# Mixture-of-experts block: expert rows sent to their tokens' rows by an indirect write, and a last stage of plain transfers

## The chip, the cores and the metric

The kernel runs on one core of a Trainium2 chip. Its time is that of one launch on the device, in microseconds (us), taken as the median of several runs. Below, PE is TensorE, DVE is VectorE, ACT is ScalarE, POOL is GpSimd and SP is SyncE. Each of them works through a list of instructions of its own, in order; they meet only at semaphores. DMAs are issued by SP, ACT or POOL and carried by 16 shared DMA engines.

## What is computed

One transformer layer in fp32 on 4 sequences of 1024 tokens with 512 columns: modulated layer norm, causal attention with 16 heads, a gated residual, and then a mixture of 16 experts of which each token takes two. The second half, where the change lies:

```python
h = _layernorm(x) * (1 + cb) + sb
gate_scores = sigmoid(h @ Wg.T + balance_bias)
topk_scores, topk_idx = top_k(gate_scores, 2)
topk_scores = topk_scores / (topk_scores.sum(-1, keepdims=True) + 1e-06)
hid = silu(einsum('td,edh->teh', h, W1))            # 512 -> 256, per expert
out = einsum('teh,te,ehd->td', hid, combine, W2)    # 256 -> 512, weighted sum of the two experts
x = x + gb * out
```

## The kernel before

The 4096 tokens are 32 tiles of 128 (`TT`). The program has four parts, one after the other, each in a block at whose end all engines meet.

**Attention** (the first three quarters of the time) ends with `x1_dram`, the residual after attention by tile, and `h2_dram`, the normalized rows that the experts read. The change does not touch it.

**Routing** (L1072 to L1208). DVE finds each token's two experts and weights, counts the tokens of each expert, and gives every pair of token and choice a row in a list that is sorted by expert; each expert's part is filled up to a multiple of 128. So the list falls into `SLOTS` = 80 slots of 128 rows, and a slot has one expert (`expert_of`). `slot_of` keeps, for each token, the two rows of the list that are its own. In a loop over the 32 tiles (L1193) DVE and POOL build selection matrices, and PE multiplies them into `tok_ps`: for each row of the list the number of its token. L1208 copies this to `tokens`. Meanwhile all weights, `w1_sb` and `w2_sb`, are loaded.

**Experts** (L1250 to L1369): one step a slot, in a loop that is unrolled by four. The engines work at different ages of a slot:

- POOL copies the slot's 128 token numbers to a fixed place (`idx`, L1258), waits for that copy (L1259), and issues an indirect DMA (L1260) that gathers these rows of `h2_dram` into one of four buffers `xg`. For slot s it first waits until PE has transposed slot s-4, whose buffer it takes (L1257).
- PE transposes `xg` (L1274), multiplies the slot before by W1 (L1285), and the one before that by W2 in six fp32r products (L1297).
- ACT copies the transposed rows (L1313), rounds W2 to fp32r (`w2_hi`, L1320), and applies silu (L1324) and rounds the result (L1326).
- DVE copies W1 of the slot's expert (`w1_now`, L1341), forms the rest of W2 (`w2_lo`, L1346) and of the hidden rows (`hid_lo`, L1349), and copies the result out of PSUM into one of four buffers `y_sb` (L1356), after the write that last used this buffer has landed (`y_out`).
- SP writes each `y_sb` to `y_dram`, in list order, 128 rows together (L1367).

`wait_apart` (L157) puts a wait and an increment of a spare semaphore on the engine as an instruction of their own. The whole POOL step before:

```python
wait_apart(pool, xt_ps_r, s - 3)
nc.gpsimd.tensor_copy(idx[:, k:k + 1], tokens[:, ds(s, 1)]).then_inc(idx_ready, 1)
wait_apart(pool, idx_ready, s + 1)
pool.indirect_dma_start(out=xg[:, k, :], ..., in_=h2_dram, ...).then_inc(xg_in[k], 16)
```

**Last stage** (L1380 to L1425): a tile at a time, with four buffers of each kind. POOL gathers the two expert rows of each token out of `y_dram` by `slot_of`, two indirect DMAs a tile (L1387); SP loads the tile of `x1_dram` (L1397); DVE does four operations of 128x512: row a times its weight (L1414), plus row b times its weight (L1418), times `gb` (L1421), plus the residual (L1425); ACT issues the write of `out` (L1403). The buffers lie in the place of W1, which is no longer needed; so in the trace they have the name `w_sb`.

Of the kernel before, what the change touches and what calls it, by code (L numbers as in the profile page):

```python
# [19 lines left out]
P = 128  # L20
# [118 lines left out]
def adaln_block(nc, x, w_qkv_t, w_o_t, wg_t, bal, w1, w2, c_t, w_mod, ident, masks, rope, k_ones,  # L139
# [13 lines left out]
    with ctx:  # L153
# [856 lines left out]
        y_dram = nc.dram_tensor("y_dram", [SLOTS * P, D], f32, kind="Internal").ap()  # L1010

        with ExitStack() as part:
# [9 lines left out]
            slot_of = sb("slot_of", [P, TT, 2], i32)  # L1022
            weight = sb("weight", [P, TT, 2])
            expert_of = sb("expert_of", [1, SLOTS], i32)
            tokens = sb("tokens", [P, SLOTS], i32)
# [9 lines left out]
            with ExitStack() as inner:  # L1035
# [6 lines left out]
                ids = tmp("ids", [P, TT])  # L1042
# [29 lines left out]
                with nc.Block() as block:  # L1072
# [54 lines left out]
                    def _(dve):  # L1127
# [64 lines left out]
                        v.engine_nop().then_inc(pos_ready, 1)  # L1192
                        for t in range(TT):  # L1193
                            if t >= 4:
                                dve.wait_ge(ids_ps, t - 3)
                            v.tensor_tensor(sel_row[:, t % 4, 0, :], count[:, :], row_f[:, t, 0:1].to_broadcast([P, P]),
                                            ALU.is_equal).then_inc(tile_selected, 1)

                            for k in range(2):
                                v.tensor_scalar(sel_tile[:, t % 4, k, :], count_s, tile_f[:, t, k:k + 1], ids[:, t:t + 1],  # L1200
                                                ALU.is_equal, ALU.mult).then_inc(tile_selected, 1)
# [10 lines left out]
            idx = sb("idx", [P, 4], i32)  # L1212
# [9 lines left out]
            idx_ready = sem("idx_ready")  # L1222
# [6 lines left out]
            with ExitStack() as inner:  # L1229
# [20 lines left out]
                with nc.Block() as block:  # L1250
                    @block.gpsimd
                    def _(pool):
                        def body(s, k, ages):
                            if 0 in ages:

                                if 3 in ages:
                                    wait_apart(pool, xt_ps_r, s - 3)  # L1257
                                nc.gpsimd.tensor_copy(idx[:, k:k + 1], tokens[:, ds(s, 1)]).then_inc(idx_ready, 1)  # L1258
                                wait_apart(pool, idx_ready, s + 1)  # L1259
                                pool.indirect_dma_start(  # L1260
                                    out=xg[:, k, :], out_offset=None, in_=h2_dram,
                                    in_offset=bass.IndirectOffsetOnAxis(ap=idx[:, k:k + 1], axis=0))\
                                    .then_inc(xg_in[k], 16)
                        steps(pool, body)
# [66 lines left out]
                    def _(dve):  # L1331
# [3 lines left out]
                        def body(s, k, ages):  # L1335
# [16 lines left out]
                            if 2 in ages:  # L1352
                                dve.wait_ge(y_ps_r, s - 1)

                                dve.wait_ge(y_out[(k + 2) % 4], PRIMED + 4 * (s - 2 - (k + 2) % 4))
                                nc.vector.tensor_copy(y_sb[:, (k + 2) % 4, :], yo_ps[:, k % 2, :])\  # L1356
                                    .then_inc(y_read, 1)
                        steps(dve, body)

                    @block.sync  # L1360
                    def _(sp):
                        for k in range(4):
                            sp.sem_inc(y_out[k], PRIMED)
                        with sp.Fori(0, SLOTS // 4) as i:
                            for k in range(4):
                                sp.wait_ge(y_read, PRIMED + i * 4 + k + 1)
                                sp.dma_start(y_dram[ds((i * 4 + k) * P, P), :], y_sb[:, k, :]).then_inc(y_out[k], 16)  # L1367
                        for k in range(4):
                            sp.wait_ge(y_out[k], PRIMED + 16 * (SLOTS // 4))  # L1369


            w1_space = w1_sb[:, :, :, :].rearrange("p e c f -> p (e c f)").rearrange("p (k t d) -> p k t d", k=8, d=D)
            ya, yb, xr, res = (w1_space[:, k, :, :] for k in range(4))
            yab_in = [[sem(f"y{n}_in{k}") for k in range(4)] for n in "ab"]
            xr_in = [sem(f"xr_in{k}") for k in range(4)]
            out_s = [sem(f"out_s{k}") for k in range(4)]
            m_a, m_b, m_g, m_x = sem("m_a"), sem("m_b"), sem("m_g"), sem("m_x")
            out_tiles = out.rearrange("b (t p) d -> (b t) p d", p=P)

            with nc.Block() as block:  # L1380
                @block.gpsimd
                def _(pool):
                    for t in range(TT):
                        for n, dst in enumerate((ya, yb)):
                            if t >= 4:
                                pool.wait_ge(m_b, t - 3)
                            pool.indirect_dma_start(  # L1387
                                out=dst[:, t % 4, :], out_offset=None, in_=y_dram,
                                in_offset=bass.IndirectOffsetOnAxis(ap=slot_of[:, t, n:n + 1], axis=0))\
                                .then_inc(yab_in[n][t % 4], 16)  # L1390

                @block.sync
                def _(sp):
                    for t in range(TT):
                        if t >= 4:
                            sp.wait_ge(m_x, t - 3)
                        sp.dma_start(xr[:, t % 4, :], x1_dram[t, :, :]).then_inc(xr_in[t % 4], 16)  # L1397

                @block.scalar
                def _(act):  # L1400
                    for t in range(TT):
                        act.wait_ge(m_x, t + 1)
                        act.dma_start(out_tiles[t, :, :], res[:, t % 4, :]).then_inc(out_s[t % 4], 16)  # L1403
                    for k in range(4):
                        act.wait_ge(out_s[k], 16 * (TT // 4))

                @block.vector
                def _(dve):
                    for t in range(TT):
                        k = t % 4  # L1410
                        dve.wait_ge(yab_in[0][k], 16 * (t // 4 + 1))
                        if t >= 4:
                            dve.wait_ge(out_s[k], 16 * (t // 4))
                        nc.vector.tensor_scalar(res[:, k, :], ya[:, k, :], weight[:, t, 0:1], None, ALU.mult)\  # L1414
                            .then_inc(m_a, 1)
                        dve.wait_ge(yab_in[1][k], 16 * (t // 4 + 1))
                        dve.wait_ge(m_a, t + 1)  # L1417
                        nc.vector.scalar_tensor_tensor(out=res[:, k, :], in0=yb[:, k, :], scalar=weight[:, t, 1:2],  # L1418
                                                       in1=res[:, k, :], op0=ALU.mult, op1=ALU.add).then_inc(m_b, 1)
                        dve.wait_ge(m_b, t + 1)  # L1420
                        nc.vector.tensor_tensor(res[:, k, :], res[:, k, :], gb_b[:, t // NT, :], ALU.mult)\  # L1421
                            .then_inc(m_g, 1)
                        dve.wait_ge(m_g, t + 1)
                        dve.wait_ge(xr_in[k], 16 * (t // 4 + 1))
                        nc.vector.tensor_tensor(res[:, k, :], res[:, k, :], xr[:, k, :], ALU.add).then_inc(m_x, 1)  # L1425


def _constants(np):
# [14 lines left out]
    tok_ids = np.ascontiguousarray(np.arange(TT * P, dtype=np.float32).reshape(TT, P).T)  # L1443
# [35 lines left out]
```

## Time and profile before

| | us |
|---|---|
| median of 3 runs (1788.75 to 1792.32) | 1788.76 |
| the profiled execution's own time | 1794.68 |
| its span, first to last instruction | 1792.9 |
| attention, until about | 1332 |
| routing, about | 1332 to 1394 |
| experts, first index copy to the end of the last `y_sb` copy | 1394.07 to 1692.92 |
| last stage, first DMA issue to the end | 1695.57 to 1792.9 |

The stages are read from the timeline. The profiled execution took 5.92 us more than the median, and its time is 1.78 us above its span. PE is busy for 84% of the span, DVE for 74%, ACT for 41%, POOL for 40%; these are averages over stages that have different limits. A row of the timeline gives an instruction's start and duration, and in brackets how long its engine had been idle and who ended that. A busy POOL row of an indirect DMA is the time that POOL takes to issue it, not the transfer.

### The profile page before, as it was taken

The page shows a single profiled execution, that of the slowest core. Times are in us where ns is not written, and L with a number is a line of the kernel's source. Part 1 is how long each engine was busy: PE and PEld are TensorE (multiplying, and loading weights), DVE is VectorE, ACT ScalarE, POOL GpSimd, SP SyncE. Part 2 cuts the span into 40 slices and gives each one's busy share as a digit, 9 for nine tenths or more (in the row PEclk, how much of TensorE's full clock was granted, in tenths as well). Part 3 has the DMA queues.
Part 4 walks back from the last instruction along what each step waited for, and adds up shares of the span by engine and source line. Part 5 has one row for each costly group of instructions (what it writes and reads, how often), then busy time and mean ns, then how long its engine had stood idle before and what let it go on. Part 6 is the DMA issues. An engine that isn't in the chain of part 4 may idle for free. (4 is left out here: it accounts for less than half of the span.)

```text
span 1792.9 us, 29315 instructions
## 1 busy us (share of the span) xinstructions
PE 1513.2 (84%) x9300; PEld 1060.5 (59%) x9300; DVE 1330.9 (74%) x2591; ACT 736.6 (41%) x1191; POOL 711.3 (40%) x708
## 2 busy tenths in 40 slices
PE   5379999899999879999988999999856899999700
PEld 0256665556566556656655565665425799999600
DVE  5377778877777987677797767777648677777698
ACT  1024455433445434344543334546410566666400
POOL 3122444443435434333543423355414433333275
PEclk9699999989999988999998999999975899999955
DMA  7654334524244443423445342423237344444499
GB/s 273 210 157 147 117 93 140 147 91 159 86 130 126 114 158 96 155 84 123 136 121 156 100 146 84 128 85 95 77 145 315 119 145 146 146 142 146 138 363 341
DMA packets 133473, 263.55 MB, mean 147 GB/s; under 512 B 15960, under 2 KB 69720, under 8 KB 132336
## 3 DMA queue, kind: packets, MB, share of 16 engines
q1 hardware_dynamic: 112368, 189.76, 33.1%
q0 software_dynamic: 11808, 40.90, 7.1%
q10 hardware_dynamic: 9184, 31.46, 4.4%
q8 instruction: 61, 1.00, 0.2%
q14 instruction: 52, 0.43, 0.1%
HBM read 176.03 MB, written 86.03 MB: 146 GB/s over the span
## 5 line engine op out<-in xcount | busy, mean ns | idle before, releaser
L767 DVE TENSOR_REDUCE neg_max<-ring 128x1 f32<-128x512 f32 (+3 forms) x768 | 405.3, 550 | 49.6 <-PE ring L537 34.0
L664 ACT ACTIVATE probs<-ring 128x1024 f32<-128x1024 f32 (+3 forms) x384 | 310.8, 811 | 235.0 <-PE ring L567 173.4
L532 PE MATMUL ring<-stack_t 96*128 96x512 f32 (+3 forms) x768 | 301.7, 415 | 10.8 <-DVE parts L834 10.8
L993 POOL TENSOR_TENSOR rope_a<-rope_a,rope_b 128x256 f32<-128x256 f32 x128 | 127.4, 995 | 395.4 <-DVE rope_b L853 395.4
L509 PE MATMUL ring<-w_parts,h_hi 128*128 128x384 f32 x1024 | 278.2, 353 | 1.6 <-DVE h_lo L827 1.5
L562 PE MATMUL ring<-stack_t 128*128 128x512 f32 (+3 forms) x768 | 253.2, 397 | 7.9 <-ACT probs L664 3.6
L978 POOL TENSOR_TENSOR prob_sum<-prob_sum,probs 128x1024 f32<-128x1024 f32 (+3 forms) x128 | 232.7, 1818 | 25.7 <-ACT probs L664 24.5
L532 PEld LDWEIGHTS ring<-stack_t 96*128 96x128 f32 x768 | 147.7, 197 | 157.6 <-issue 66.6
L509 PEld LDWEIGHTS ring<-w_parts,h_hi 128*128 128x128 f32 x1024 | 184.7, 196 | 2.6 <-DVE h_lo L827 2.5
L509 PE MATMUL ring<-w_parts,h_lo 128*128 128x384 f32 x512 | 174.8, 341 | 0.0
L583 PE MATMUL y_ps<-probs,v_tok 128*32 128x512 f32 (+3 forms) x1536 | 170.0, 516 | 2.3 <-ACT probs L664 2.3
L1285 PE MATMUL up_ps<-xg_t,w_now 128*128 128x128 f32 x1280 | 157.7, 277 | 0.0
L562 PEld LDWEIGHTS ring<-stack_t 128*128 128x128 f32 x768 | 145.4, 200 | 20.0 <-issue 11.9
L848 DVE TENSOR_TENSOR rope_a<-ring,trig 128x256 f32<-128x256 f32 x128 | 54.0, 422 | 135.9 <-ACT v_tok L680 135.9
L1285 PEld LDWEIGHTS up_ps<-xg_t,w_now 128*128 128x128 f32 x1280 | 151.0, 194 | 0.1
L680 ACT COPY v_tok<-ring 128x128 f32<-128x128 f32 x128 | 34.1, 266 | 276.9 <-PE ring L509 276.9
L1346 DVE TENSOR_TENSOR w_lo<-w_sb,w_hi 128x1024 fp32r<-128x1024 f32 x80 | 98.0, 1225 | 61.3 <-ACT w_hi L1320 61.2
L876 DVE TENSOR_TENSOR prob_sum<-prob_sum,probs 128x1024 f32<-128x1024 f32 (+3 forms) x128 | 121.6, 950 | 3.8 <-ACT probs L664 3.8
L606 PE MATMUL ring<-w_out,y_t 128*128 128x512 f32 x256 | 117.8, 604 | 5.9 <-DVE y_t L793 5.9
L537 PE MATMUL ring<-masks_b,ident_b 128*128 128x128 bf16 x512 | 121.1, 237 | 0.0
L567 PE MATMUL ring<-masks_b,ident_b 128*128 128x128 bf16 x512 | 115.8, 232 | 0.0
L1260 POOL DMA_INDIRECT xg<-h_dram,idx x80 | 82.4, 1030 | 64.3 <-POOL idx L1258 61.4
(155 smaller groups left out, 2488.2 us busy)
## 6 DMA issues: line engine op xcount, KB each, us to landing
stack_t<-stack_dram SPq DMA_DIRECT2D x384, 128.0 KB, 3.0
stack_dram<-parts SPq DMA_DIRECT2D x64, 512.0 KB, 2.7
w_parts<-w_dram SPq DMA_DIRECT2D x32, 768.0 KB, 7.0
y_dram<-y_sb SPq DMA_DIRECT2D x80, 256.0 KB, 2.0
x_in<-x SPq DMA_DIRECT2D x32, 256.0 KB, 3.4
x<-x SPq DMA_DIRECT2D x32, 256.0 KB, 3.3
x_dram<-x SPq DMA_DIRECT2D x32, 256.0 KB, 2.9
h_dram<-h SPq DMA_DIRECT2D x32, 256.0 KB, 2.0
```

What stands on the lines that cost most here:

```text
L509: mm = nc.tensor.matmul(ring[:, BANK[use], 0:384], lhs[:, c, cols], rhs[:, c, :], start=(k == 0), stop=(k == len(products) - 1))
L532: mm = nc.tensor.matmul(ring[:, BANK[use], 0:width], stack_t[0:MROW, i % 2, 0, h, qt * P:qt * P + P], stack_t[0:MROW, i % 2, 1, h, kc * 51 ...
L537: mm = nc.tensor.matmul(ring[:, BANK[use], width - P:width], ident_b[:, :], masks_b[:, 0, :], start=False, stop=True)
L562: mm = nc.tensor.matmul(ring[:, bank, q0:QC], stack_t[:, i % 2, 1, h, kt * P:kt * P + P], stack_t[:, i % 2, 0, h, qc * QC + q0:(qc + 1) * QC],
L583: mm = nc.tensor.matmul(y_ps[DH * h:DH * h + DH, q0:QC], v_tok[:, i % 2, kt, h, :], probs[:, (step - 1 + h // 2) % PROBS, h % 2, q0:QC], s ...
L606: mm = nc.tensor.matmul(ring[:, BANK[use], :], y_t[:, g, t * P:t * P + P], w_out[:, g, :], start=(g == 0), stop=(g == G - 1))
L664: nc.scalar.activation(probs[:, step % PROBS, :, q0:QC], ring[:, bank:bank + 2, q0:QC], ACT.Exp)\
L767: nc.vector.tensor_reduce(neg_max[:, which, t, h:h + 1], ring[:, BANK[use], 0:width], AX.X, ALU.max, negate=True).then_inc(s_max, 1)
L876: nc.vector.tensor_tensor(total[:, :, q0:QC], then[:, :, q0:QC], now[:, :, q0:QC], ALU.add)\
L978: nc.gpsimd.tensor_tensor(total[:, :, q0:QC], then[:, :, q0:QC], now[:, :, q0:QC], ALU.add)\
L993: nc.gpsimd.tensor_tensor(rope_a[:, t % 2, :], rope_a[:, t % 2, :], rope_b[:, :], ALU.add)\
L1285: mm = nc.tensor.matmul(up_ps[:, j, f * P:f * P + P], w1_now[:, j, c, f * P:f * P + P], xg_t[:, j, c, :], start=(c == 0), stop=(c == C - 1))
```

## The change

`y_dram` gets rows of its own for each token: row 2·token + choice, and behind these 8192 rows one spare row for each row of the list, where padding goes. Routing builds the table `rows_of` from the same products as before: plane 0 is the row of `y_dram` for each row of the list, plane 1 the token to gather. In the experts' loop POOL now does two things a slot: `fetch(s)` is the gather as before, and `send(s-6)` is an indirect write of the finished `y_sb` to its tokens' rows. SP no longer writes `y_dram`; it loads the first 12 residual tiles there, two for every eight slots. DVE's copy into `y_sb` waits for a new semaphore `y_free`, which POOL raises at the start of `send`, after the write that last used the buffer. In the last stage a tile's 256 rows lie together: SP loads them in one plain DMA of 512 KB, 4 KB for each token, into one of eight buffers, and the residual for tiles 12 to 31. ACT does the multiplication of the second row by its weight, DVE the other three operations, and the result is written from the buffer itself.

The diff, cut to what bears on the order of work:

```diff
-        y_dram = nc.dram_tensor("y_dram", [SLOTS * P, D], f32, kind="Internal").ap()
+        y_dram = nc.dram_tensor("y_dram", [2 * TT * P + SLOTS * P, D], f32, kind="Internal").ap()
...
+                        for k in range(2):
+                            last = v.scalar_tensor_tensor(out=carried[:, :, k], in0=ids[:, 0:TT], scalar=float(k),
+                                                          in1=slot_f[:, :, k], op0=ALU.add, op1=ALU.subtract)
+                        done(last)
...
-                        v.tensor_copy(tokens[:, :], tok_ps[:, :]).then_inc(r_last, 1)
+                        done(v.tensor_tensor(rows_of[:, 0, :], tok_ps[:, :], ids[:, TT:TT + SLOTS], ALU.add))
+                        done(v.tensor_scalar_min(rows_of[:, 1, :], rows_of[:, 0, :], 2 * TT * P - 1))
+                        v.tensor_scalar(rows_of[:, 1, :], rows_of[:, 1, :], 1, None, ALU.arith_shift_right).then_inc(r_last, 1)
...
+                        def fetch(s, k, again):
+                            if again:
+                                wait_apart(pool, xt_ps_r, s - 3)
+                            nc.gpsimd.tensor_copy(idx[:, 1, k:k + 1], rows_of[:, 1, ds(s, 1)]).then_inc(idx_ready, 1)
+                            wait_apart(pool, idx_ready, s + 1)
+                            pool.indirect_dma_start(
+                                out=xg[:, k, :], out_offset=None, in_=h2_dram,
+                                in_offset=bass.IndirectOffsetOnAxis(ap=idx[:, 1, k:k + 1], axis=0)).then_inc(xg_in[k], 16)
+
+                        def send(s, k, again):
+                            if again:
+                                wait_apart(pool, y_out[k], 4 * (s - k))
+                            pool.sem_inc(y_free, 1)
+                            nc.gpsimd.tensor_copy(idx[:, 0, k:k + 1], rows_of[:, 0, ds(s, 1)]).then_inc(to_ready, 1)
+                            wait_apart(pool, y_read, PRIMED + s + 1)
+                            wait_apart(pool, to_ready, s + 1)
+                            pool.indirect_dma_start(
+                                out=y_dram, out_offset=bass.IndirectOffsetOnAxis(ap=idx[:, 0, k:k + 1], axis=0),
+                                in_=y_sb[:, k, :], in_offset=None).then_inc(y_out[k], 16)
+
+                        LAG = 6
...
+                        with pool.Fori(3, SLOTS // 4) as i:
+                            s0 = pool.snap(i * 4)
+                            for k in range(4):
+                                fetch(s0 + k, k, True)
+                                send(s0 + (k - LAG), (k - LAG) % 4, True)
...
-                                dve.wait_ge(y_out[(k + 2) % 4], PRIMED + 4 * (s - 2 - (k + 2) % 4))
+                                dve.wait_ge(y_free, s - 1)
...
-                                sp.dma_start(y_dram[ds((i * 4 + k) * P, P), :], y_sb[:, k, :]).then_inc(y_out[k], 16)
+                        for t in range(EARLY):
+                            if t % 2 == 0:
+                                sp.wait_ge(y_read, PRIMED + 4 * (t // 2 + 1))
+                            sp.dma_start(x_early[:, t, :], x1_dram[t, :, :]).then_inc(early_in, 16)
...
+                        if t >= DEPTH:
+                            sp.wait_ge(out_s[k], 16 * (t // DEPTH))
+                        sp.dma_start(y_pair[:, k, :, :],
+                                     y_dram[2 * P * t:2 * P * t + 2 * P, :].rearrange("(p n) d -> p n d", n=2)).then_inc(y_in[k], 16)
+                        if t >= EARLY:
+                            sp.dma_start(x_late[:, t - EARLY, :], x1_dram[t, :, :]).then_inc(late_in[k], 16)
...
+                            nc.scalar.activation(y_pair[:, k, 1, :], y_pair[:, k, 1, :], ACT.Copy, scale=weight[:, t, 1:2])\
+                                .then_inc(m_b, 1)
...
-                        nc.vector.tensor_scalar(res[:, k, :], ya[:, k, :], weight[:, t, 0:1], None, ALU.mult)\
-                            .then_inc(m_a, 1)
```

How the change stands in the engines' lists, at two places. (The lines of the changed kernel have numbers of their own.) First POOL in the experts' loop, one of its four unrolled slots before; rows L159 and those named ISA are register arithmetic for a wait's value or an address:

```order
L1258 ISA [waits xt_ps_r]
L1258 COPY idx<-tokens 128x1
L159 REGISTER_ALU
L1260 DMA xg<-h_dram,idx 128x512 [waits idx_ready]
L159 REGISTER_ALU
```

And one slot of the changed kernel's loop:

```order
L1266 ISA [waits xt_ps_r]
L1266 COPY idx<-rows_of 128x1
L159 REGISTER_ALU
L1268 DMA xg<-h_dram,idx 128x512 [waits idx_ready]
L159 ISA
L1276 ISA [waits y_out2]
L1276 COPY idx<-rows_of 128x1
L159 REGISTER_ALU
L159 REGISTER_ALU [waits y_read]
L1279 DMA y_dram<-y_sb,idx 18432x512 [waits to_ready]
```

POOL's list holds two index copies and two indirect DMAs a slot where it held one of each, and the second DMA stands behind a wait for DVE's copy into `y_sb`.

Second, DVE in the experts' loop of the changed kernel, from one slot's W1 copy to the copy into `y_sb`; before, that last copy (L1356) waited for `y_out2`, the landing of SP's write, in the place of `y_free`:

```order
L1373 ISA [waits up_r]
L1373 COPY w_now<-w_sb 128x1024
L1375 ISA
L1375 TENSOR_LOAD expert_of
L1375 ISA x2
L1378 ISA [waits w2_hi_r]
L1378 TENSOR_TENSOR w_lo<-w_sb,w_hi 128x1024
L1381 TENSOR_TENSOR hid_lo<-hid,hid_hi 128x256 [waits hid_hi_r]
L1388 COPY y_sb<-yo_ps 128x512 [waits y_free,y_ps_r]
```

DVE's order is the same as before; what moved is who lets its last copy go, now POOL.

## Rows read from the trace of the kernel before

**Rows 1.** Busy by stretch: length, PE, PEld, DVE, ACT, POOL, clock, DMA share, GB/s

```profile
1425.00:1550.00 125.00, 125.00 (x899) 114.22 (x898) 97.57 (x139) 83.21 (x139) 41.62 (x69) 1.00 0.44 145
...
1703.00:1766.00 63.00, 0.00 (x0) 0.00 (x0) 58.25 (x92) 0.00 (x0) 48.98 (x47) 0.50 0.99 369
```

**Rows 2.** Timeline of POOL in the experts' loop, settled: start, us, what

```profile
1543.52 0.18 POOL L1258 COPY idx<-tokens 128x1 int32 x1 [1.68 <-PE xt_ps L1274]
1544.49 1.14 POOL L1260 DMA_INDIRECT xg<-h_dram,idx  x1 [0.79 <-POOL idx L1258]
1547.13 0.18 POOL L1258 COPY idx<-tokens 128x1 int32 x1 [1.51 <-PE xt_ps L1274]
```

**Rows 3.** Timeline of DVE in the experts' loop, settled, one slot

```profile
1546.83 0.68 DVE L1356 COPY y_sb<-yo_ps 128x512 f32<-128x512 f32 x1
1547.45 0.69 DVE L1341 COPY w_now<-w_sb 128x1024 f32 x1
1548.84 1.23 DVE L1346 TENSOR_TENSOR w_lo<-w_sb,w_hi 128x1024 fp32r<-128x1024 f32 x1 [0.69 <-ACT w_hi L1320]
1549.98 0.42 DVE L1349 TENSOR_TENSOR hid_lo<-hid,hid_hi 128x256 fp32r<-128x256 f32 x1
```

**Rows 4.** Timeline of POOL in the experts' first slots, before it waits for PE

```profile
1401.50 0.96 POOL L1260 DMA_INDIRECT xg<-h_dram,idx  x1 [0.79 <-POOL idx L1258]
1402.46 0.19 POOL L1258 COPY idx<-tokens 128x1 int32 x1
1403.44 0.97 POOL L1260 DMA_INDIRECT xg<-h_dram,idx  x1 [0.79 <-POOL idx L1258]
1404.42 1.01 POOL L1258 COPY idx<-tokens 128x1 int32 x1
...
1408.63 1.34 POOL L1260 DMA_INDIRECT xg<-h_dram,idx  x1 [0.79 <-POOL idx L1258]
...
1411.49 2.02 POOL L1260 DMA_INDIRECT xg<-h_dram,idx  x1 [0.79 <-POOL idx L1258]
```

**Rows 5.** Timeline of DVE in the same first slots

```profile
1404.16 1.23 DVE L1346 TENSOR_TENSOR w_lo<-w_sb,w_hi 128x1024 fp32r<-128x1024 f32 x1 [7.42 <-ACT w_hi L1320]
...
1407.11 0.69 DVE L1341 COPY w_now<-w_sb 128x1024 f32 x1 [0.32 <-issue]
1407.90 1.23 DVE L1346 TENSOR_TENSOR w_lo<-w_sb,w_hi 128x1024 fp32r<-128x1024 f32 x1
```

**Rows 6.** Timeline of DVE in routing: a small operation on 64 columns

```profile
1364.25 0.22 DVE L1190 SCALAR_TENSOR_TENSOR row_f<-tile_f,slot_f 128x64 f32<-128x64 f32 x1
```

**Rows 7.** DMA issues: count, KB each, median us from issue to landing

```profile
y_dram<-y_sb SPq DMA_DIRECT2D x80, 256.0 KB, 2.0
...
xg<-h_dram,idx POOLq DMA_INDIRECT x80, 3.4
```

**Rows 8.** DMA queues of POOL, SP, ACT, 1695 to 1793: packets, MB, share

```profile
q0 software_dynamic: 5120, 16.78, 45.6%
q1 hardware_dynamic: 4608, 8.39, 24.7%
q10 hardware_dynamic: 4608, 8.39, 22.3%
```

**Rows 9.** Timeline of DVE: end of the experts, first and last tiles after

```profile
1692.23 0.69 DVE L1356 COPY y_sb<-yo_ps 128x512 f32<-128x512 f32 x1 [0.97 <-PE yo_ps L1297]
1702.17 0.49 DVE L1414 TENSOR_SCALAR w_sb<-w_sb,weight 128x512 f32<-128x512 f32 x1 [9.25 <-DMA w_sb<-y_dram,slot_of]
...
1785.44 0.75 DVE L1418 SCALAR_TENSOR_TENSOR w_sb<-w_sb,weight 128x512 f32<-128x512 f32 x1
...
1787.56 0.48 DVE L1414 TENSOR_SCALAR w_sb<-w_sb,weight 128x512 f32<-128x512 f32 x1
1788.14 0.75 DVE L1418 SCALAR_TENSOR_TENSOR w_sb<-w_sb,weight 128x512 f32<-128x512 f32 x1
...
1789.65 0.69 DVE L1425 TENSOR_TENSOR w_sb<-w_sb 128x512 f32<-128x512 f32 x1
```

More of the change, by code:

```diff
@@ L1041, in adaln_block @@
                 count_e, count_s = count[:, 0:E], count[:, 0:SLOTS]
-                ids = tmp("ids", [P, TT])
+                slot_of = tmp("slot_of", [P, TT, 2], i32)
+                ids = tmp("ids", [P, TT + SLOTS])
+                carried = tmp("carried", [P, TT, 2])
                 sel_row = tmp("sel_row", [P, 4, 2, P])
@@ L1220, in adaln_block @@
             y_sb = sb("y_sb", [P, 4, D])
-            idx_ready = sem("idx_ready")
+            idx_ready, to_ready, y_free = sem("idx_ready"), sem("to_ready"), sem("y_free")
             xg_in = [sem(f"xg_in{k}") for k in range(4)]
@@ L1252, in _ @@
                     def _(pool):
[L1253 to L1263, printed above, removed]
@@ new lines, in _ @@
+                        LAG = 6
+                        for s in range(12):
+                            fetch(s, s % 4, s >= 4)
+                            if s >= LAG:
+                                send(s - LAG, (s - LAG) % 4, s >= LAG + 4)
+                        with pool.Fori(3, SLOTS // 4) as i:
[3 more added lines that the diff above has]
+                                send(s0 + (k - LAG), (k - LAG) % 4, True)
@@ L1266, in _ @@
+                        for s in range(SLOTS - LAG, SLOTS):
+                            send(s, s % 4, True)
+                        for k in range(4):
+                            pool.wait_ge(y_out[k], 16 * (SLOTS // 4))
                     @block.tensor
@@ L1361, in _ @@
                     def _(sp):
[L1362 to L1366, printed above, removed]
-                                sp.dma_start(y_dram[ds((i * 4 + k) * P, P), :], y_sb[:, k, :]).then_inc(y_out[k], 16)
-                        for k in range(4):
-                            sp.wait_ge(y_out[k], PRIMED + 16 * (SLOTS // 4))
@@ new lines, in _ @@
+                        sp.wait_ge(early_in, 16 * EARLY)
+            DEPTH = 8
+            y_pair = w1_sb[:, :, :, :].rearrange("p e c f -> p (e c f)").rearrange("p (t k d) -> p t k d", t=2 * DEPTH, d=D)
+            x_late = w2_sb[:, :, :, :].rearrange("p e f d -> p (e f) d")
+            y_in = [sem(f"y_in{k}") for k in range(DEPTH)]
+            late_in = [sem(f"late_in{k}") for k in range(DEPTH)]
+            out_s = [sem(f"out_s{k}") for k in range(DEPTH)]
+            m_b, m_w, m_g, m_x = sem("m_b"), sem("m_w"), sem("m_g"), sem("m_x")
@@ L1378, in adaln_block @@
             out_tiles = out.rearrange("b (t p) d -> (b t) p d", p=P)
             with nc.Block() as block:
[L1381 to L1390, printed above, removed]
```

62 lines of the change are left out of this document (30 added, 32 removed).

## The prediction, made before the changed kernel ran

> **What bounds the kernel now.** I first read busy time by stretch, to see what each stage is limited by. In the experts' stage PE is busy for all of 125.00 us at a granted clock of 1.00, that is 2.4 GHz; POOL for 41.62 us; the DMA engines have 0.44 of their time taken [rows 1]. In the last stage DVE is busy 58.25 of 63.00 us and POOL 48.98, but the DMA share is 0.99 at 369 GB/s [rows 1]. So PE sets the pace of the experts, and the last stage has three near limits, of which the DMA engines are the tightest.
>
> Then I read POOL's timeline in the experts' stage. From one index copy to the next it takes 3.61 us (1543.52 to 1547.13), and POOL idles 1.5 to 1.7 of them, waiting for PE's transposes [rows 2]. What is not idle is a chain that can't overlap with itself: copy 0.18, then 0.79 until the DMA that needs the copy starts, then 0.96 to 1.14 for the DMA. The first slots, where POOL does not wait for PE, confirm that: from DMA start to DMA start 1401.50 to 1403.44, 1.94 us [rows 4].
>
> Last I laid POOL's and DVE's first slots side by side, to see how POOL's instructions grow. The copy at 1404.42 took 1.01 and ended 0.04 after DVE's `w_lo`, which ran until 1405.39 [rows 4, 5]. The DMA at 1408.63 took 1.34 and ended at 1409.97, 0.84 after the `w_lo` that had started at 1407.90 [rows 4, 5]. But the DMA at 1403.44 took 0.97 although a `w_lo` started at 1404.16, within it [rows 4, 5]. So a POOL instruction that starts while DVE runs `w_lo` or the W1 copy is held to that one's end; one that has started is not.
>
> The Trainium skill says of this (SBUF — State Buffer, "Who interferes with whom") that DVE and GpSimd share a pair of ports as an exclusive lock, taken by a DVE copy in a two-port mode or by one with two SBUF inputs, and that the loser blocks for the whole instruction. The held starts agree with it (1.01 for 0.19), the unhindered DMA of 0.97 not.
>
> **The experts' stage after.** POOL issues two indirect DMAs a slot, each behind its own copy. Without any hold that is 2 x 1.94 = 3.88 us a slot, above PE's 3.61, so POOL becomes the bound and its idle time, the cover under which I could have costed the write at nothing, is used up.
>
> Then the holds. DVE's copy into `y_sb` needs `y_free`, which POOL's sequencer raises as it passes the gather of the same turn on; so DVE starts that copy about when the gather starts. Counting from there: DVE's W1 copy starts at 0.62 (1546.83 to 1547.45 [rows 3]) and lasts to 1.31; POOL's gather ends at 0.97, its next index copy is held to 1.35; `w_lo` starts at 1.41 (1407.11 to 1407.90 when nothing else holds it [rows 5]) and lasts 1.23, to 2.64; POOL's write would start at 1.35 + 0.79 = 2.14, is held, and ends at 2.64 + 0.84 = 3.48; copy 0.18; 0.79; the next gather starts at 4.45. By then DVE is through with `hid_lo` and waits for `y_free`, so the pattern repeats. The turn is 0.62 + 0.79 + 1.23 + 0.84 + 0.18 + 0.79 = **4.45 us**, 0.84 more than now.
>
> The trace has no indirect write. Its POOL time lies between 0 (POOL only hands it on) and 2.02, the longest gather [rows 4]. I take a gather's 0.97, the same 128 rows of 2 KB by the same engine; up to 1.34 it would change nothing in this walk, since the write is held until 3.48 anyway.
>
> 80 slots, of which the last six come at PE's pace, since no gathers stand between those writes; one more goes for the first: 73 x 0.84 = **+61 us**. Bounds for the turn: 3.88 with no hold (73 x 0.27 = +20), and twice what an indirect DMA takes when its starts hit DVE at random, (1411.49 - 1403.44)/3 = 2.68 in the first slots [rows 4], so 5.36 (+128).
>
> What else moves there costs nothing: SP's 80 writes become POOL's, the bytes are the same, and 12 residual loads of 256 KB fall under a DMA share of 0.44 [rows 1]; each SP wait for `y_read` has only more such loads behind it.
>
> **Smaller terms.** Routing: two more operations ahead of the loop and three in the place of one behind it, four more in all at 0.22 [rows 6], all on the path: **+1**. Between 0 and 1.5, were all to start late. Hand-over: the last `y_sb` copy ends at 1692.92 [rows 9]; then SP's plain write landed in 2.0, while an indirect DMA takes 3.4 and stands 0.79 behind what it waits for [rows 2, 7]; less the 0.2 that SP needed: **+2**. At least 0, at most 4.
>
> **The last stage.** From 1695 to 1793 the three queues took 45.6 + 24.7 + 22.3 = 92.6% of 98 us, 90.7 us [rows 8]. The expert rows (16.78 MB) and the output stay; I price the 4 KB pieces from SP's queue as the gathers now, 44.7 us, since SP's and ACT's own price per MB (24.2 and 21.9 us for 8.39) gives 43.7 to 48.4 [rows 8]. Of the residual 12 of 32 tiles go: 24.2 x 12/32 = **-9 us**. DVE loses one of four operations: from L1418 to the next one 2.70 us, of which 0.58 go (1787.56 to 1788.14), leaves 2.12 [rows 9], 68 us for 32 tiles, below the 82 of the DMAs. So POOL's and DVE's savings are hidden here, and ACT's new operation as well. The best case is DVE alone: 68, plus 7 until its first operation as now (1695 to 1702.17), plus 2.6 from its last (1790.34) to the end [rows 9], 77 for 98, -20. At worst 0: the bytes are fewer and no engine has more to do than now's bound.
>
> **Sum**: 61 + 1 + 2 - 9 = +55. The span goes from 1792.9 to 1848, that execution from 1794.68 to 1850. It stood 5.92 above the median, 1788.76, so I forecast **1844 us**.
>
> **The rivals.**
> - No holds (0.18). In its settled state POOL now meets DVE's free time: copies of 0.18 and mostly DMAs of 0.96 [rows 2], though DVE has the ports for 0.69 + 1.23 + 0.42 = 2.34 of each turn [rows 3]. With four starts a turn rather than two, and DVE released by POOL itself, I believe this less. 20 + 3 - 9 = +14: 1803.
> - Holds as in the first slots (0.10). If the index copy loses to `w_lo` as well, a turn comes to 5.36: 128 + 3 - 9 = +122: 1911. Against it, the copies there got in as soon as one DVE instruction ended.
> - Faster (0.09). If a write costs POOL little, a turn fits into 3.61 and PE stays the bound. That needs 3.61 - 1.94 - 0.18 - 0.79 = 0.70 us or less for it, and no holds. Then 0 + 3 - 9 = -6: 1783, with the best last stage 1772. For it speaks only that no write was seen.
> - The lock throughout (0.02). In this mechanism every DVE hold stops POOL, also within a DMA: 3.88 + 2.34 = 6.22, 73 x 2.61 = +191, together +185: 1973. The DMA at 1403.44 speaks against it. [...]
> - The change does little (0.03): the write costs POOL just what is free, and the last stage stays as it is, so 1789 to 1792.
> - The forecast's own case has 0.58. It holds turns of 4.2 to 4.7 us (+43 to +80) and last stages from -20 to 0: 1815 to 1872.
>
> **How the numbers follow.** What a measurement of this kernel can tell from no change is about 0.2%, 3.6 us. Slower: 0.58, 0.16 of the first rival's 0.18 (its rest has a last stage good enough to even out), 0.10 and 0.02, together 0.86. Faster 0.09. Same: 0.02 and 0.03, 0.05. The range goes from 1797, a turn without holds and a last stage some us better than its term, to 1890, a turn of 5.0. Outside lie the faster case and no change (0.12), half of the second rival and the lock throughout (0.07).
>
> **What would show it.** Right: POOL without waits for `xt_ps` in the experts' stage, a turn of some 4.4 us there, DVE's `y_sb` copy waiting for POOL, PE with gaps of 0.8 us a slot, and index copies or writes that end just after a `w_lo` or W1 copy. The last stage should be 9 us shorter at a DMA share near 0.99. Wrong in its main step: POOL still idles for PE, or a turn stays near 3.61; then the write is cheap. Wrong in its size: a turn of 3.9 with POOL instructions at 0.18 and 0.97 (no holds), or writes well over 1.3 us. A last stage far shorter than 89 us with DVE always busy would say that the DMA engines were not its bound.

## The result, and the profile after

| | before | after |
|---|---|---|
| median, us | 1788.76 (4 runs, 1787.52 to 1792.32) | 1853.88 (4 runs, 1849.92 to 1857.80) |
| span of the profiled execution | 1792.9 | 1856.0 |
| first index copy of the experts | 1394.07 | 1396.55 |
| first index copy to the end of the last `y_sb` copy | 298.85 | 372.11 |
| end of that copy to SP's first DMA of the last stage | 2.65 | 5.59 |
| that DMA to the end | 97.33 | 81.75 |

The changed kernel takes 1.0363 times as long as before, 95% interval 1.0347 to 1.0379. The spans of the two profiled executions differ by 63.1 us (the medians by 65.1), and the table gives the account: +2.5 ahead of the experts, +73.3 in them, +2.9 at the hand-over, -15.6 in the last stage. The forecast was 1844 us, from 61 + 1 + 2 - 9.

First the changed kernel's busy time by stretch (length, PE, PEld, DVE, ACT, POOL, clock, DMA share, GB/s), against [rows 1]:

```profile
1425.00:1550.00 125.00, 103.16 (x697) 89.19 (x696) 78.84 (x107) 65.47 (x108) 80.37 (x109) 1.00 0.42 139
1783.00:1850.00 67.00, 0.00 (x0) 0.00 (x0) 59.84 (x86) 19.49 (x28) 0.00 (x0) 0.50 1.02 395
```

PE no longer fills the experts' stage; POOL's busy time has gone from 41.62 to 80.37 us. The last stage still runs with its DMA engines full, at 395 GB/s where it had 369. Next, POOL's timeline in the experts' loop, two turns (L1266 and L1268 are the gather's copy and DMA, L1276 and L1279 the write's), against [rows 2]:

```profile
1541.40 0.21 POOL L1266 COPY idx<-rows_of 128x1 int32 x1
1542.39 0.99 POOL L1268 DMA_INDIRECT xg<-h_dram,idx  x1 [0.79 <-POOL idx L1266]
1543.38 0.65 POOL L1276 COPY idx<-rows_of 128x1 int32 x1
1544.85 1.31 POOL L1279 DMA_INDIRECT y_dram<-y_sb,idx  x1 [0.82 <-POOL idx L1276]
1546.16 0.21 POOL L1266 COPY idx<-rows_of 128x1 int32 x1
1547.15 0.99 POOL L1268 DMA_INDIRECT xg<-h_dram,idx  x1 [0.79 <-POOL idx L1266]
1548.14 0.20 POOL L1276 COPY idx<-rows_of 128x1 int32 x1
1549.16 1.00 POOL L1279 DMA_INDIRECT y_dram<-y_sb,idx  x1 [0.82 <-POOL idx L1276]
1550.16 0.31 POOL L1266 COPY idx<-rows_of 128x1 int32 x1
1551.27 0.99 POOL L1268 DMA_INDIRECT xg<-h_dram,idx  x1 [0.79 <-POOL idx L1266]
```

POOL now waits only for itself: in brackets stands its own index copy, 0.79 or 0.82 each time; the waits for PE of [rows 2] are gone. The first turn takes 4.76 us (1542.39 to 1547.15). DVE's timeline beside it, against [rows 3]:

```profile
1542.44 0.69 DVE L1388 COPY y_sb<-yo_ps 128x512 f32<-128x512 f32 x1 [1.59 <-POOLq L1275]
1543.29 0.69 DVE L1373 COPY w_now<-w_sb 128x1024 f32 x1 [0.16 <-issue]
1544.06 1.23 DVE L1378 TENSOR_TENSOR w_lo<-w_sb,w_hi 128x1024 fp32r<-128x1024 f32 x1
...
1547.14 0.69 DVE L1388 COPY y_sb<-yo_ps 128x512 f32<-128x512 f32 x1 [1.52 <-POOLq L1275]
1548.36 0.69 DVE L1373 COPY w_now<-w_sb 128x1024 f32 x1 [0.52 <-issue]
1549.20 1.23 DVE L1378 TENSOR_TENSOR w_lo<-w_sb,w_hi 128x1024 fp32r<-128x1024 f32 x1 [0.15 <-issue]
```

DVE's `y_sb` copy waits for POOL's sequencer (POOLq) and starts with the gather. In the first turn the W1 copy (1543.29 to 1543.98) holds POOL's index copy of 1543.38 until 1544.03, and `w_lo` (to 1545.29) holds the write of 1544.85 until 1546.16, 0.87 later. In the second DVE's W1 copy comes late by 0.52 us of its own issue, after POOL's short copy, and `w_lo` starts 0.04 after the write: neither the write's copy nor the write is held, only the next copy for 0.11 (0.31, until 0.04 after `w_lo`), and the turn is 4.12 (1547.15 to 1551.27). Every fourth turn of the loop is of this kind (4.10 to 4.13); the others take 4.70 to 4.78, two with a longer gap apart. Here `w_lo` keeps its 1.23 and the write its 1.00 side by side. The Trainium skill (SBUF — State Buffer, "SBUF: two separate sides") lets whichever of the two starts first have the port pair for its whole instruction; this pair of rows does not show that.

Grouped by line (count, busy us, mean ns, idle before and who ended it), 1430 to 1670:

```profile
L1279 POOL DMA_INDIRECT y_dram<-y_sb,idx x53 | 65.7, 1239 | 44.7 <-POOL idx L1276 32.7 <-PE xt_ps L1306 9.9 <-issue 2.1
L1268 POOL DMA_INDIRECT xg<-h_dram,idx x52 | 51.7, 994 | 42.2 <-POOL idx L1266 40.1 <-issue 2.0
L1276 POOL COPY idx<-rows_of 128x1 int32 (+1 forms) x52 | 27.1, 522 | 0.0
L1266 POOL COPY idx<-rows_of 128x1 int32 (+1 forms) x52 | 12.0, 231 | 0.0
```

The means add to 0.994 + 1.239 + 0.522 + 0.231 = 2.99 us, with 0.79 and 0.82 between copy and DMA to 4.60: that is the turn, 0.99 above 3.61 (two single gaps of some 2 us, put down to issue, lift the mean of this window to 4.64). The 9.9 us that stand with PE's `xt_ps` are 12 of the writes' gaps of 0.82, as long as those beside the copy; the write has no wait for `xt_ps`, so they are no wait for PE. Unheld, with both copies at 0.20 and the write at 1.00, it would be 4.00.

### The profile page after: what moved, and what is told of

Its sections match the earlier page's. It is cut to its first block and busy times, and to the rows that moved or that the text cites. A ratio compares the mean times of both kernels' runs of the same rounds, so it can differ in the third digit from the quotient of the medians.

```text
span 1856.0 us, 29436 instructions
## 1 busy us (share of the span) xinstructions
PE 1530.8 (82%) x9300; PEld 1064.2 (57%) x9300; DVE 1326.7 (71%) x2563; ACT 761.6 (41%) x1223; POOL 787.2 (42%) x804
## 5 line engine op out<-in xcount | busy, mean ns | idle before, releaser
L1317 PE MATMUL up_ps<-xg_t,w_now 128*128 128x128 f32 x1280 | 162.9, 281 | 56.8 <-ACT xg_t L1345 35.6
L1279 POOL DMA_INDIRECT y_dram<-y_sb,idx x80 | 99.7, 1246 | 69.3 <-POOL idx L1276 49.1
L1388 DVE COPY y_sb<-yo_ps 128x512 f32<-128x512 f32 x80 | 55.3, 691 | 100.1 <-POOLq L1275 98.9
```

The costliest lines, as they stand in the source:

```text
L1317: mm = nc.tensor.matmul(up_ps[:, j, f * P:f * P + P], w1_now[:, j, c, f * P:f * P + P], xg_t[:, j, c, :], start=(c == 0), stop=(c == C - 1))
```

## The experiments

My theory: POOL is the bound by its two chained pairs of copy and DMA, and by the holds behind DVE. Rivals: the hand-shake between DVE and POOL; the indirect write itself; the loop; other parts of the change. Each run stands beside runs of the kernel before on the same chip, so ratios are to those.

**The write alone undone** (e1_list_order). POOL's `send` goes, and SP writes as before:

```diff
-                                dve.wait_ge(y_free, s - 1)
+                                dve.wait_ge(y_out[(k + 2) % 4], PRIMED + 4 * (s - 2 - (k + 2) % 4))
...
+                            sp.wait_ge(y_read, PRIMED + s + 1)
+                            sp.dma_start(y_dram[s * P:s * P + P, :], y_sb[:, k, :]).then_inc(y_out[k], 16)
```

> Leaves out the order of the rows: as in the kernel before, SP writes each expert tile plainly in list order behind the y copy, POOL only gathers (one index copy and one indirect DMA a slot), and the last stage of the change reads rows that are not its tokens'. The routing, the early residual reads and the new last stage stay. Theory (POOL's second pair of copy and indirect DMA makes the turn 4.59 us, and nothing else of the change costs in the expert stage): turn 3.61 as in the kernel before, last stage 82 us instead of 97 as in the changed kernel, hand-over and routing +2 to +5: 1775 to 1781 us. Rival A (the early residual reads or the changed routing have a part in the 73 us of the expert stage): turn above 3.7, 1785 us or more. Rival B (the last stage is only quicker because the expert stage before it is slower and leaves it emptied queues): last stage 90 us or more, 1785 to 1792.

1771.6 us, ratio 0.9913 (0.9890 to 0.9936). The last stage of this run reads rows that are not its tokens', as many and as long. Busy time of 1425 to 1550:

```profile
1425.00:1550.00 125.00, 125.00 (x902) 114.45 (x902) 97.68 (x139) 83.56 (x140) 41.54 (x70) 1.00 0.49 162
```

PE is busy for all of 125.00 us again, the experts take 298.3 us (1388.25 to 1686.55) where they took 298.85 before the change, and from SP's first load the last stage takes 81.5 us (1689.11 to 1770.6). So the whole cost sits in `send`, and the last stage gains as much behind experts at PE's pace. The time came out 3 us under my span.

**No index copies** (e2_no_copies, and once more as e12_no_copies_again). The loop is written out, so each DMA takes its column of the table as it is:

```diff
-                                wait_apart(pool, xt_ps_r, s - 3)
-                            nc.gpsimd.tensor_copy(idx[:, 1, k:k + 1], rows_of[:, 1, ds(s, 1)]).then_inc(idx_ready, 1)
-                            wait_apart(pool, idx_ready, s + 1)
+                                pool.wait_ge(xt_ps_r, s - 3)
...
-                                in_offset=bass.IndirectOffsetOnAxis(ap=idx[:, 1, k:k + 1], axis=0)).then_inc(xg_in[k], 16)
+                                in_offset=bass.IndirectOffsetOnAxis(ap=rows_of[:, 1, s:s + 1], axis=0)).then_inc(xg_in[k], 16)
```

and the same for the write. With the copies go the waits for them, and the waits for `xt_ps` and `y_read` are no longer instructions of their own.

> Same result as the changed kernel: POOL's loop is written out for all 80 slots, so that both indirect DMAs take their row numbers straight from the routing's table, and no index copy stands ahead of either. Theory (POOL is the bound by its two chained pairs, 1.94 us each, and holds behind DVE): each DMA at 0.97 to 1.0 with 0.3 between two that wait for nothing makes 2.6 us of POOL a slot, 3.3 with holds, so POOL drops under PE's 3.61 and the turn goes back to 3.61: 1775 to 1785 us. Rival A (the hand-shake costs: DVE waits for y_free, which POOL raises only when it gets there, and POOL for y_read): the cycle from y_free over the 0.69 us y copy to the write stays, turn 4.2 or more, 1825 us or more. Rival B (the indirect write itself, held behind DVE, is what costs): turn 4.3, 1832 us or more.

1776.27 us, 0.9928 (0.9900 to 0.9957); the second time, 

> The kernel of e2_no_copies once more, beside e11_four_between on the same chip, for the interval of the faster version against the kernel before: 1771 to 1780 us, 0.5 to 0.9% less than the kernel before.

1777.33 us, 0.9927 (0.9913 to 0.9942). Busy time of 1425 to 1550, and POOL by line, of the first of the two:

```profile
1425.00:1550.00 125.00, 125.00 (x902) 114.37 (x901) 97.07 (x139) 83.63 (x140) 91.18 (x71) 1.00 0.50 166
```

```profile
L1266 POOL DMA_INDIRECT xg<-h_dram,rows_of x67 | 100.3, 1498 | 20.4 <-issue 20.4
L1275 POOL DMA_INDIRECT y_dram<-y_sb,rows_of x67 | 78.6, 1172 | 43.8 <-DVE y_sb L1379 42.6 <-issue 1.2
```

PE is full again, and so the same result is had 0.7% faster than before the change. The holds have not gone: gather and write take 1.50 and 1.17, 0.73 above twice 0.97. But 0.30 stands between two DMAs where copy and wait were about 1.0, so POOL has room: the gaps ahead of the 67 writes are 43.8 us, 0.65 each, and nearly all is put down to DVE's `y_sb`. As 0.30 would stand there anyway, about 0.35 us a slot are free.

**The loop written out, copies kept** (e10_unrolled_copies), because e2_no_copies changed the loop as well:

```diff
-                        for s in range(12):
+                        for s in range(SLOTS):
                             fetch(s, s % 4, s >= 4)
...
-                        with pool.Fori(3, SLOTS // 4) as i:
```

> Same result as the changed kernel: POOL's loop written out for all 80 slots as in e2_no_copies, but with both index copies and their waits kept. Theory (the chain of copy and DMA is what costs, not the loop's registers and branches): turn 4.4 to 4.7, 1840 to 1860 us. Rival (the loop and its register waits make the gaps of 0.79 and 0.82 us, and e2_no_copies won by leaving the loop): turn 3.61 to 3.9, 1776 to 1800 us.

1849.31 us, 1.0332 (1.0316 to 1.0349). POOL by line:

```profile
L1279 POOL DMA_INDIRECT y_dram<-y_sb,idx x52 | 64.3, 1237 | 43.8 <-POOL idx L1276 31.9 <-PE xt_ps L1301 9.8 <-issue 2.1
L1268 POOL DMA_INDIRECT xg<-h_dram,idx x52 | 51.5, 991 | 42.1 <-POOL idx L1266 40.1 <-issue 2.0
```

The 0.79 and 0.82 us behind the copies stand as in the loop. So it is the copies with their waits, not the loop.

**A second gather in the kernel before** (e6_second_gather), into a spare buffer; no indirect write, no `y_free`:

```diff
...
+                                nc.gpsimd.tensor_copy(idx2[:, k:k + 1], tokens[:, ds(s, 1)]).then_inc(idx2_ready, 1)
+                                wait_apart(pool, idx2_ready, s + 1)
+                                pool.indirect_dma_start(out=xg2[:, k, :], out_offset=None, in_=h2_dram, ...)
```

> The kernel before, with a second index copy and a second gather a slot into a spare buffer that nobody reads; SP writes the y tiles as before, there is no indirect write and no y_free. Theory (POOL's second chained pair and the holds make the turn, whatever the pair carries): POOL waits for PE no longer, turn 4.2 to 4.7, 1833 to 1870 us. Rival A (it was the indirect write) and rival B (it was the hand-shake between DVE and POOL): turn 3.61, 1786 to 1792 us.

1866.67 us, 1.0437 (1.0408 to 1.0465). POOL by line (L1272 is the added gather):

```profile
L1272 POOL DMA_INDIRECT xg<-h_dram,idx x52 | 70.7, 1359 | 42.1 <-POOL idx L1270 40.1 <-PE xt_ps L1288 2.0
L1264 POOL DMA_INDIRECT xg<-h_dram,idx x52 | 50.8, 976 | 42.1 <-POOL idx L1262 40.1 <-issue 2.0
L1262 POOL COPY idx<-tokens 128x1 int32 x52 | 21.7, 417 | 0.3
L1270 POOL COPY idx<-tokens 128x1 int32 x52 | 13.1, 252 | 0.4
```

The means and the two gaps of 0.79 add to 4.6 us: the same loss without any write. A second gather costs POOL what the write does.

**`y_free` raised by the landing** (e5_free_by_landing). SP waits for each write's landing and raises it:

```diff
-                            pool.sem_inc(y_free, 1)
...
+                        sp.sem_inc(y_free, 4)
+                        for s in range(SLOTS - 4):
+                            sp.wait_ge(y_out[s % 4], 16 * (s // 4 + 1))
+                            sp.sem_inc(y_free, 1)
```

> Same result as the changed kernel: y_free is raised by SP as soon as the write of four slots earlier has landed, no longer by POOL when it reaches the send of the slot; POOL's own work is untouched. Theory (POOL is the bound, DVE's wait for y_free is only slack): DVE's wait in front of the y copy goes or moves, the turn stays 4.4 to 4.7 (where the holds fall differently, not below 3.9): 1835 to 1860 us, at the least 1801. Rival A (the hand-shake is the bound: POOL to DVE by y_free, DVE to POOL by y_read): turn falls to 3.61 to 3.9, 1776 to 1801 us.

1866.97 us, 1.0444 (1.0388 to 1.0501). POOL by line:

```profile
L1278 POOL DMA_INDIRECT y_dram<-y_sb,idx x50 | 70.5, 1410 | 42.2 <-POOL idx L1275 40.1 <-issue 2.1
L1268 POOL DMA_INDIRECT xg<-h_dram,idx x49 | 48.7, 993 | 39.8 <-POOL idx L1266 37.8 <-issue 2.0
L1266 POOL COPY idx<-rows_of 128x1 int32 x49 | 24.3, 495 | 0.0
L1275 POOL COPY idx<-rows_of 128x1 int32 (+1 forms) x50 | 15.8, 316 | 0.0
```

DVE no longer waits for POOL, and nothing is won: the means and the gaps of 0.79 and 0.82 add to a turn of 4.82. The rival falls. The time lies above my span as well. Freed from POOL's pace, DVE runs at other times beside POOL's starts: the write's mean rises from 1.24 to 1.41 and the gather's copy from 0.23 to 0.50, while the write's copy falls from 0.52 to 0.32. Together they are held 0.2 longer a turn; so DVE's wait for `y_free`, which looked like a loss, seems to have kept some holds away.

**Shorter holds** (e4_short_holds). DVE's W1 copy and `w_lo` leave out three quarters of their columns:

```diff
+                                part = slice(0, C if isinstance(s, int) else 1)
...
+                                n = D if isinstance(s, int) else D // 4
-                                nc.vector.tensor_tensor(w2_lo[:, j, :, :], w2_sb[:, ds(e, 1), :, :].squeeze(1),
+                                nc.vector.tensor_tensor(w2_lo[:, j, :, 0:n], w2_sb[:, ds(e, 1), :, 0:n].squeeze(1),
```

> Leaves out three quarters of the columns of DVE's W1 copy and of its W2 rest from slot 4 on (0.69 and 1.23 us become about 0.2 and 0.35); everything else as in the changed kernel. Theory (3.88 us of the turn are POOL's own two pairs, the rest of 4.59 are holds of a DMA's start by these two DVE operations): turn 3.9 to 4.1, like the one slot in four of the changed kernel that has an unheld write (4.12): 1803 to 1818 us. Rival A (POOL is not held by DVE, the time above 3.88 is the hand-shake y_free and y_read): turn 4.4 or more, 1840 us or more. Rival B (DVE itself is the bound with its 3.0 us of work and its waits): the turn falls by about the 1.4 us that DVE saves, to PE's 3.61, 1780 us.

1820.42 us, 1.0176 (1.0145 to 1.0207). POOL by line:

```profile
L1279 POOL DMA_INDIRECT y_dram<-y_sb,idx x56 | 66.0, 1179 | 47.1 <-POOL idx L1276 34.4 <-PE xt_ps L1306 10.7 <-issue 2.1
L1268 POOL DMA_INDIRECT xg<-h_dram,idx x57 | 56.5, 991 | 46.1 <-POOL idx L1266 44.1 <-issue 2.0
L1276 POOL COPY idx<-rows_of 128x1 int32 x57 | 13.0, 228 | 0.0
L1266 POOL COPY idx<-rows_of 128x1 int32 x56 | 11.5, 205 | 0.0
```

The held copy has gone from 0.52 to 0.23, but the write still has 1.18 where I had counted it free. `hid_lo`, which is untouched, now stands where `w_lo` stood, and a write that starts in it ends 0.87 after it:

```profile
1543.07 0.42 DVE L1383 TENSOR_TENSOR hid_lo<-hid,hid_hi 128x256 fp32r<-128x256 f32 x1
1543.12 1.24 POOL L1279 DMA_INDIRECT y_dram<-y_sb,idx  x1 [0.82 <-POOL idx L1276]
```

The turn, 4.2 by the same sum, lies between my figure and the rival's, and the time 2 us above my span.

**The last stage, one piece at a time.** The kernel before with the 12 early residual tiles alone (e8_before_early), and with ACT's multiplication alone (e13_act_multiplies):

```diff
+                            if s % 8 == 3 and s < 48:
+                                for t in range(s // 4, s // 4 + 2):
+                                    sp.dma_start(x_early[:, t, :], x1_dram[t, :, :]).then_inc(early_in, 16)
```

> The kernel before with one piece of the change alone: the 12 residual tiles are read in the experts' stage, SP's loop written out for it; experts and last stage otherwise as before (two gathers a tile on POOL, four operations on DVE). Theory of the prediction (the DMA engines bind that stage, what POOL and DVE lose is hidden): 9 us less, 1779 us. Rival (DVE with its 2.70 us a tile and 86 us for 32 tiles is the next bound, 88 us stand now between its first and last operation): 1 to 4 us less, 1784 to 1787 us.

1789.56 us, 1.0003 (0.9987 to 1.0020): nothing, where the theory had 9 us and the rival 1 to 4.

```diff
+                            nc.scalar.activation(yb[:, t % 4, :], yb[:, t % 4, :], ACT.Copy, scale=weight[:, t, 1:2])\
+                                .then_inc(m_a, 1)
...
-                        nc.vector.tensor_scalar(res[:, k, :], ya[:, k, :], weight[:, t, 0:1], None, ALU.mult)\
```

> The kernel before with another piece of the change alone: in the last stage ACT multiplies the second expert row by its weight, DVE does three operations in the place of four (2.11 in the place of 2.70 us a tile); the gathers, the four buffers and all 32 residual tiles stay as they were. Theory (DVE with its 2.70 us a tile set the pace there, and POOL's two gathers of 0.95 with 0.30 before each, 2.50 a tile, and the DMA engines, 33.6 MB at 410 GB/s or 2.56 a tile, stand close behind): 3 to 6 us less than before, 1783 to 1787 us. Rival (the prediction's reading: the DMA engines set the pace and what DVE loses is hidden): 0 to 2 us less, 1787 to 1790 us.

1793.96 us, 1.0017 (0.9996 to 1.0038): nothing either, and my expectation of 3 to 6 us falls. Busy time from 1703 to 1766 of the one and then of the other:

```profile
1703.00:1766.00 63.00, 0.00 (x0) 0.00 (x0) 58.78 (x93) 0.00 (x0) 48.99 (x47) 0.50 0.95 332
```

```profile
1703.00:1766.00 63.00, 0.00 (x0) 0.00 (x0) 47.77 (x69) 16.59 (x23) 49.26 (x46) 0.50 1.02 378
```

With fewer bytes the DMA engines drop to 332 GB/s and DVE is as full as before, 58.78 for 58.25. With DVE relieved it is DVE that idles (47.77), and the DMA engines move 378. What neither run relieves is POOL. Its waits in the last stage (in total, times, longest), of the kernel before, of e8_before_early, and twice of e13_act_multiplies:

```profile
POOL w_sb L1387 <- issue: 19.2, 63, 0.3
POOL w_sb L1393 <- issue: 18.9, 62, 0.3
POOL w_sb L1387 <- issue: 17.4, 57, 0.3
POOL w_sb L1387 <- DVE w_sb L1421: 1.9, 6, 0.3
```

The 64 gathers stand 0.30 us apart throughout: in the kernel before, 66.9 us of gathers and 19.2 of gaps fill all of the 86.1 us from the first one's start to the last one's end (1696.26 to 1782.32). That is 2.69 us a tile, in step with DVE's 2.70. In e13_act_multiplies the gathers fill 88.0 us (1689.92 to 1777.87), 2.75 a tile. So POOL's issue was a limit of this stage beside DVE, and with DVE relieved it holds the time where it was. The DMA engines were not the tightest limit: with 12 tiles (3.15 MB) less to carry, nothing was gained. The gathers alone were not taken out in any run.

Then e2_no_copies without the early tiles (e9_no_early):

```diff
-            EARLY = 12
+            EARLY = 0
```

> As e2_no_copies, without the early residual reads: all 32 tiles are read in the last stage. Theory (bytes bind the last stage): 3.15 MB more at 395 GB/s are 8.0 us, by the prediction's term 9: 1784 to 1786 us. Rival (DVE's 2.11 us a tile or ACT's order binds it, the DMA engines have room): 0 to 3 us more, 1776 to 1779 us.

1783.42 us, 0.9960 (0.9945 to 0.9976), about 6 us behind e2_no_copies (0.0032 of 1790; the intervals are 6 and 10 us wide, so the size is rough). Its busy time from 1703 to 1766:

```profile
1703.00:1766.00 63.00, 0.00 (x0) 0.00 (x0) 53.01 (x75) 18.08 (x26) 0.00 (x0) 0.50 1.04 410
```

The same bytes as in e13_act_multiplies and a DMA share above 1 in both, but 410 GB/s in plain 4 KB pieces for 378 with gathers of 2 KB. Here POOL issues nothing; there its pace alone gives that rate, 1.05 MB a tile in 2.75 us being 381 GB/s. There are also eight buffers for four. Whether the size of the pieces has a part in it stays open.

**Loads in the hand-over** (e7_late_between, then e11_four_between with four tiles):

```diff
+                        sp.wait_ge(w2_hi_r, SLOTS)
+                        sp.wait_ge(w2_lo_r, SLOTS)
+                        for t in range(EARLY, EARLY + BETWEEN):
+                            sp.dma_start(x_late[:, t - EARLY, :], x1_dram[t, :, :]).then_inc(late_in[t % DEPTH], 16)
```

> As e2_no_copies, and ten of the twenty late residual tiles are asked for by SP as soon as DVE and ACT have read the last of W2, ahead of the hand-over to the last stage. Theory (the last stage is bound by its bytes at 395 GB/s, and the hand-over leaves the DMA engines free for some 7 us): the ten tiles are 2.62 MB, 6.6 us; 4 to 6.6 us less than e2_no_copies' 1776.3: 1769.7 to 1772.3 us. Rival (the ten issues of about 0.45 us on SP, or their bytes, put off the first y loads by as much): no gain, 1776 to 1780 us.

1774.05 us, 0.9929 (0.9905 to 0.9953). SP's timeline:

```profile
1679.54 5.12 SPq L1396 DMA_DIRECT2D w_sb<-x_dram  x10
1691.17 4.50 SPq L1412 DMA_DIRECT2D w_sb<-y_dram  x8
```

The last `y_sb` copy ended there at 1682.46, so the first y load stands 8.7 us behind it, where e2_no_copies has 4.6 (1689.97 to 1694.60): what the ten tiles save is mostly given back, as the rival had it, and the ratio is that of e2_no_copies.

> As e7_late_between with four tiles in the place of ten. Theory (in e7_late_between the ten tiles were still landing 7 us after the last write was issued, and the first y load was put off by 4 us; four tiles, 1.05 MB or 2.6 us, end before that write): 1 to 2.6 us less than e2_no_copies, 1773.5 to 1775.5. Rival (any such load shares the queues with the last writes and gives back what it gains): no difference from e2_no_copies, 1775.5 to 1778.

1774.24 us, 0.9903 (0.9887 to 0.9920), beside 0.9927 (0.9913 to 0.9942) of e12_no_copies_again on the same chip. The intervals touch; whether four tiles help stays open.

## Why the prediction was right, and where its sizes were off

**The bound: right.** POOL took over from PE in the experts' stage, its waits for `xt_ps` went, DVE's `y_sb` copy waits for POOL, and copies and writes end behind W1 copies and `w_lo`. e6_second_gather and e2_no_copies show it from both sides.

**The turn, 4.45: too short, 4.60 by the rows.** The step that failed is "DVE's W1 copy starts at 0.62". I took 0.62 from a DVE that had not waited [rows 3]; behind its wait for `y_free` it is 0.85 (1542.44 to 1543.29, with 0.16 of issue). From the gather's start that puts the index copy's end at 1.64 for 1.35, `w_lo` at 1.67 for 1.41, the write's end at 3.77 for 3.48 and the next gather at 4.76 for 4.45. The held turn is thus 0.3 longer than forecast, and the one in four in which DVE is later still is 4.12, 0.3 shorter: that the mean lies within 0.15 of the forecast is in part luck. The other steps stood: the gather 0.99 for 0.97, the write unheld 1.00 for the 0.97 that I had chosen, and 0.87 for 0.84 behind `w_lo`. The stage cost 73 us for 61.

**Routing, +1:** `row_f` starts at 1365.90, 1.65 us later than before [rows 6], and this is ahead of the added operations; of the 2.5 us at the first index copy 0.8 are the change's. **Hand-over, +2:** 2.9. POOL's last write was issued at 1769.87, 1.21 us after the `y_sb` copy had ended (1768.66), because the write before it and an index copy stood in front, not only the 0.79:

```profile
1767.89 0.99 POOL L1279 DMA_INDIRECT y_dram<-y_sb,idx  x1 [1.18 <-DVE y_sb L1388]
1768.89 0.19 POOL L1276 COPY idx<-rows_of 128x1 int32<-128x1 int32 x1
1769.87 0.99 POOL L1279 DMA_INDIRECT y_dram<-y_sb,idx  x1 [0.79 <-POOL idx L1276]
```

**The last stage, -9: -15.6, and for a partly wrong reason.** The step that failed is "POOL's and DVE's savings are hidden here", which rests on the DMA engines being the tightest limit. POOL's gathers and DVE set the pace, at 2.69 and 2.70 us a tile, and the change takes the gathers away and relieves DVE. A smaller part is the price of the plain transfers, which I had set at that of the gathers. The queues of SP and ACT in the changed kernel, 1770 to 1856, against [rows 8]:

```profile
q1 hardware_dynamic: 7488, 22.02, 66.3%
q10 hardware_dynamic: 4608, 8.39, 25.4%
```

They take 91.7% of 86 us, 78.9, where I had 90.7 - 9 = 81.6: SP's queue, 4 KB pieces and residual together, takes 2.6 us per MB for its 2.9 in [rows 8]. And of the stage's 97.3 us 6.6 had not been queue time, now it is 2.9 of 81.75. The early tiles are worth their time, about 6 us by e9_no_early for my 9, only because DVE and POOL are relieved in the same change: alone they were worth nothing (e8_before_early). The rows had it: DVE's turn of 2.70 in [rows 9] and 58.25 of 63 us in [rows 1] leave DVE hardly any free time, since most of what looks idle is the gap between operations that depend on each other. And POOL's 48.98 us are 47 gathers; with 0.30 ahead of each they fill the 63. I should have read three limits, not one and two hidden ones. What each of the two relieved ones gives by itself stays open: taking an operation from DVE alone gave nothing (e13_act_multiplies), taking the gathers alone was not tried.

The errors of the two large terms, +12 and -7, partly cancel, so the forecast is nearer than its parts. **The rivals:** "no holds" and "faster" fall by the write's own rows, 1.24 mean and 1.00 unheld, and "the lock throughout" by the pair at 1549.16 and 1549.20. "Holds as in the first slots" was too high for the change as it stands, though freeing DVE goes some way there (4.82).

## What to carry to other kernels

Before giving an engine a second job of a kind that it does already, add up its whole chain for one turn, copies and waits for its own results included: here 3.88 us could be read beforehand, and taking the two index copies and their waits out of the chain, not the write, turned 1.036 into 0.993. Take a duration between two operations from a place where the engine waits as it will wait after the change. And where several engines read nearly full, name all of them as limits: a saving on one shows only when the others are lifted too. A busy share alone can hide one, so look at what ended the gaps: POOL's 48.98 of 63 us looked like room, but it waited for no one.

## What the runs showed that I had not expected

- Two indirect DMAs that need no copy stand 0.30 us apart on POOL; behind a copy that takes 0.20 the DMA starts 0.79 to 0.82 later. Most of the copy's price is the wait for it, not its work.
- Letting DVE run freely made POOL slower: the turn went from 4.60 to 4.82 (e5_free_by_landing).
- The DMA share of the last stage read 0.99 although the DMA engines did not set its time: with fewer bytes, at 0.95 and 332 GB/s, the time stayed (e8_before_early), and without gathers they moved 410 GB/s (e9_no_early).
